# Fused LSTM and six attention layers on one core: the cell's tanh in PSUM, the norm's floor and LayerNorm's epsilon on GpSimd

### What is the reference?

```python
# LSTM step
a = xw_t + prev_h @ Wh
i, f, o = sigmoid(a[:, :H]), sigmoid(a[:, H:2*H]), sigmoid(a[:, 2*H:3*H]); g = tanh(a[:, 3*H:])
next_c = f * prev_c + i * g
next_h = o * tanh(next_c)

# each of 6 layers: 16 heads of 64, windows of 64 tokens
q, k, v = split(shift_tokens(x) @ Wqkv)
q = q / max(norm(q), 1e-12) * qs ; k = k / max(norm(k), 1e-12) * ks
q, k = rotary(q), rotary(k)
x = local_attention(q, k, v) @ Wo + x
xn = (s - mean(s)) / sqrt(var(s) + 1e-5) * g + b        # s = shift_tokens(x)
a, gate = split(xn @ W1 + b1)
x = a * gelu(gate) @ W2 + b2 + x
```

### What does the change do?

The cell's tanh is written to columns 256 to 259 of the PSUM bank of the gates, which TensorE fills in columns 0 to 255 only, and VectorE reads it there. The bank now lives through both stages of the program. The floor of the squared norms (4 a slot) and the add of LayerNorm's epsilon (1 a slot) leave VectorE's list, and GpSimd does each right ahead of the power that uses it. VectorE's second rotary add waits for a new semaphore that the rotary product raises.

```diff
+TCELL_AT = 256
 class Lstm:
-    def __init__(self, sb, sem):
+    def __init__(self, sb, sem, bank):
+        self.bank = bank
-        self.tcell = sb("tcell", [P, HC])
+        self.tcell = bank[:, TCELL_AT:TCELL_AT + HC]
     def act_cell(self, nc, act, t):
         act.wait_ge(self.cell_done, t + 1)
-        nc.scalar.activation(self.tcell[:, :], self.state[:, 4 * HC:5 * HC], ACT.Tanh, scale=0.5).then_inc(self.cell_tanh, 1)
+        nc.scalar.activation(self.tcell, self.state[:, 4 * HC:5 * HC], ACT.Tanh, scale=0.5).then_inc(self.cell_tanh, 1)
...
-        lstm = Lstm(sb, sem)
+        lstm = Lstm(sb, sem, ctx.enter_context(nc.psum_tensor("gates", [P, 512], F32)))
...
-        gates = pb("gates")
+        gates = lstm.bank
...
+        mul_done = Count(sem("mul_done"), 4)
...
                 def norm(y, c):
+                    sum_done.wait(pool, y, c + 1)
+                    hs = slice(8 * (c // 2), 8 * (c // 2) + 8)
+                    ss_in.inc(nc.gpsimd.tensor_scalar(ss[:, y.b, c, :], ss[:, y.b, c, :], NORM_FLOOR, None, ALU.max))
                     ss_in.wait(pool, y, c + 1)
-                    hs = slice(8 * (c // 2), 8 * (c // 2) + 8)
                     norm_in.inc(nc.gpsimd.tensor_tensor(qn[:, y.b, hs] if c % 2 == 0 else kn[:, hs], ss[:, y.b, c, :], power[:, 0:8], ALU.pow))
...
                 def rstd(x):
+                    aggr_done.wait(pool, x, 1)
+                    var_in.inc(nc.gpsimd.tensor_scalar(mv[:, 1:2], mv[:, 1:2], LN_EPS, None, ALU.add))
                     var_in.wait(pool, x, 1)
                     rstd_in.inc(nc.gpsimd.tensor_tensor(rsd[:, :], mv[:, 1:2], power[:, 0:1], ALU.pow))
...
-            nc.vector.memset(gates[:, :], 0.0).then_inc(bank_clear, 1)
+            nc.vector.memset(gates[:, 0:GM * QUAD], 0.0).then_inc(bank_clear, 1)
...
-                    nc.vector.tensor_tensor(heads(qk[:, c, :]), heads(raw[:, c, :]), tab.broadcast_to([P, 8, DHEAD]), ALU.mult)
+                    mul_done.inc(nc.vector.tensor_tensor(heads(qk[:, c, :]), heads(raw[:, c, :]), tab.broadcast_to([P, 8, DHEAD]), ALU.mult))
...
-                def rot_floor(y, c):
-                    sum_done.wait(dve, y, c + 1)
-                    ss_in.inc(nc.vector.tensor_scalar(ss[:, y.b, c, :], ss[:, y.b, c, :], NORM_FLOOR, None, ALU.max))
...
                 def fin_add(y, c):
+                    mul_done.wait(dve, y, c + 1)
                     turn_in.wait(dve, y, c + 1)
...
-                def var(x):
-                    aggr_done.wait(dve, x, 1)
-                    var_in.inc(nc.vector.tensor_scalar(mv[:, 1:2], mv[:, 1:2], LN_EPS, None, ALU.add))
```

More of the change, by code:

```diff
@@ L208, in dve_full @@
         dve.wait_ge(self.cell_tanh, t + 1)
-        nc.vector.scalar_tensor_tensor(self.word(t, 0), pairs(self.state[:, 0:HC]), 1.0, pairs(self.tcell[:, :]), ALU.add, ALU.mult).then_inc(self.h_full, 1)
+        nc.vector.scalar_tensor_tensor(self.word(t, 0), pairs(self.state[:, 0:HC]), 1.0, pairs(self.tcell), ALU.add, ALU.mult).then_inc(self.h_full, 1)
     def dve_rest(self, nc, dve, t):
@@ L273, in lstm_stage @@
         whp = lstm.whp
-        ps = [ctx.enter_context(nc.psum_tensor(f"gates{i}", [P, 512], F32)) for i in range(2)]
+        ps = [ctx.enter_context(nc.psum_tensor(f"sums{i}", [P, 512], F32)) for i in range(2)]
         pj = [ctx.enter_context(nc.psum_tensor(f"proj{i}", [P, 512], F32)) for i in range(2)]
@@ L1457, in rot_floor @@
                 @present
-                def rot_floor(y, c):
-                    sum_done.wait(dve, y, c + 1)
-                    ss_in.inc(nc.vector.tensor_scalar(ss[:, y.b, c, :], ss[:, y.b, c, :], NORM_FLOOR, None, ALU.max))
-                @present
                 def fin_add(y, c):
+                    mul_done.wait(dve, y, c + 1)
                     turn_in.wait(dve, y, c + 1)
@@ L1605, in slot @@
                     cell()
-                    rot_floor(y, 0)
                     h_full()
@@ L1617, in slot @@
                     h_full()
-                    rot_floor(y, 1)
                     h_rest()
@@ L1634, in slot @@
                     aggr(x)
-                    var(x)
                     gate_turn()
@@ L1656, in slot @@
                     gate_sum()
-                    rot_floor(y, 2)
                     uv()
-                    rot_floor(y, 3)
                     cell()
```

### Where does the old version spend its time?

The page is one execution under the profiler, slowest core; times in us unless marked ns, Lnnn a source line. Parts: engine busy times, 40 slices in busy tenths (PEclk is TensorE's granted clock), DMA queues, the critical chain, the costliest instruction groups (busy, mean ns, idle before and its releaser), DMA issues. The chain is left out here.

```text
span 4324.0 us, 141978 instructions
## 1 busy us (share of the span) xinstructions
PE 4118.2 (95%) x55996; PEld 2931.4 (68%) x55996; DVE 3380.0 (78%) x11907; ACT 2807.2 (65%) x8600; POOL 1587.3 (37%) x2159
## 2 busy tenths in 40 slices
PE   8997999999999999999999999999999999999997
PEld 6775666766667666676666666666666666666666
DVE  4445888888888888888888888888888888886664
ACT  3333667676676766767667666676666766767775
POOL 0002333433434333343333443343334434344443
PEclk6556999999999999999999999999999999999999
DMA  5001334334333433433433333343343333334341
GB/s 183 32 22 50 104 95 129 100 98 123 117 93 111 123 104 95 132 106 89 129 116 93 113 119 101 95 139 99 95 128 105 98 116 118 99 98 144 117 133 52
DMA packets 313608, 455.35 MB, mean 105 GB/s; under 512 B 213488, under 2 KB 241392, under 8 KB 299632
## 3 DMA queue, kind: packets, MB, share of 16 engines
q1 hardware_dynamic: 312944, 446.26, 34.0%
HBM read 380.01 MB, written 66.19 MB: 103 GB/s over the span
## 5 line engine op out<-in xcount | busy, mean ns | idle before, releaser
L917 PE MATMUL mm<-wqkv,xa 128*128 128x512 f32 x2304 | 1122.1, 609 | 0.0
L788 POOL TENSOR_TENSOR turned<-raw,rotl 128x256 f32<-128x256 f32 x768 | 587.1, 779 | 1127.3 <-issue 728.2
L175 PE MATMUL gates<-whp,hist 128*6 128x256 bf16 x21504 | 743.2, 273 | 75.7 <-DVE hist L217 70.6
L175 PEld LDWEIGHTS gates<-whp,hist 128*6 128x6 bf16 x21504 | 439.0, 85 | 420.2 <-DVE hist L217 313.7
L1230 ACT ACTIVATE pr<-st,nb,qn 128x128 f32<-128x128 f32 x1536 | 685.8, 461 | 51.8 <-DVE nb L1489 42.2
L917 PEld LDWEIGHTS mm<-wqkv,xa 128*128 128x128 f32 x2304 | 391.7, 190 | 352.9 <-issue 346.5
L190 DVE STREAM_TRANSPOSE turns<-gates 128x256 f32<-128x256 f32 x896 | 401.2, 448 | 124.5 <-PE gates L175 101.3
L182 ACT ACTIVATE state<-gsum 128x16 f32<-128x16 f32 x896 | 193.7, 216 | 464.5 <-DVE gsum L194 459.6
L186 ACT ACTIVATE tcell<-state 128x4 f32<-128x4 f32 x1032 | 211.8, 205 | 334.3 <-DVE state L204 334.1
L803 POOL COPY va<-vb 64x512 f32<-64x512 f32 x192 | 116.0, 608 | 797.2 <-ACT vb L1179 797.2
L796 POOL TENSOR_TENSOR qn<-ss,power 128x8 f32<-128x8 f32 x192 | 321.4, 1674 | 173.9 <-DVE ss L1460 165.6
(11 more groups left out here) (107 smaller groups left out, 8372.6 us busy)
## 6 DMA issues: line engine op xcount, KB each, us to landing
wqkv<-in_Wqkv SPq DMA_DIRECT2D x288, 512.0 KB, 4.4
w<-in_W SPq DMA_DIRECT2D x48, 1408.0 KB, 6.4
wo<-in_Wo SPq DMA_DIRECT2D x48, 1024.0 KB, 4.9
w<-in_W SPq DMA_DIRECT2D x48, 768.0 KB, 4.6
kT<-k_windows SPq DMA_DIRECT2D x96, 256.0 KB, 5.7
va<-v_windows SPq DMA_DIRECT2D x96, 256.0 KB, 5.7
k_windows<-kT SPq DMA_DIRECT2D x96, 256.0 KB, 4.2
v_windows<-vb SPq DMA_DIRECT2D x96, 256.0 KB, 4.5
```

Of the source, the lines that this page charges most:

```text
L175: last = nc.tensor.matmul(g[j * QUAD:j * QUAD + PARTS * BATCH, 0:GM * QUAD].rearrange("p (m c) -> p m c", c=QUAD), self.parts(t - 1, k), w ...
L788: ins = nc.gpsimd.tensor_tensor(dst[:, :, a, :], src[:, :, 1 - a, :], tab[:, :, a, :].broadcast_to([P, 8, HALF]), ALU.mult)
L917: ins = nc.tensor.matmul(mm[c % 2][:, :], shifted(xa, y.b, k), wqkv[:, c, k, :], start=(k == 1), stop=(k == 0))
```

### What were the times without the change?

| | |
|---|---|
| time, median of 3 runs | 4330.57 us (4326.21 to 4332.31) |
| the profiled execution | 4325.76 us, span 4324.0 us |
| TensorE matmul busy | 4118.2 us (95%) |
| VectorE busy | 3380.0 us (78%) |
| ScalarE busy | 2807.2 us (65%) |
| GpSimd busy | 1587.3 us (37%), 2159 instructions |
| granted TensorE clock over the span, mean | 0.954 |

### Faster or slower?

Slower: a run takes 0.63% more time than it did.

The kernel after takes 4358.45 us (4357.88 to 4362.34) against 4330.27 us before: the ratio is 1.0063, with a 95% interval of 1.0051 to 1.0075. It is 28 us slower. The two profiled executions lie further apart, 4362.34 and 4325.76 us.

A forecast was written before the change was run, and what follows sets the result against it. TensorE was taken to set the pace through most of the span, waiting longest for h's last word. 4330.6 + 14 + 2 - 2 = 4344 us; it predicted 4342 us, between 4312 and 4366, slower 0.48.

The forecast's parts named there:

- The main cause: GpSimd's queue at LayerNorm: the epsilon add ahead of the power delays power, rotary products, cell update and TensorE; +14 us.
- The size of the delay: Epsilon add with its handover on GpSimd: estimated 0.15 to 0.25 us, about 0.17 us in 84 slots, +14 us.
- The tanh: ScalarE's tanh write to PSUM and VectorE's read of it, taken as even: reductions of 684 ns from PSUM, 678 from SBUF.
- way to the other side: VectorE's stalls beside GpSimd vanish, step chain 0.15 us shorter at both waits of a slot: about 4308 us; faster 0.23.
- The slots without steps: Twelve slots with the add ahead of the power and a floor ahead of each norm in GpSimd's queue: about +2 us.
- The floors: VectorE loses 384 floors of 0.239 us, 91 us busy, mostly in the shadow of the tanh or TensorE's work.
- an earlier norm: Third rotary product on GpSimd moves forward, may collide with the chain of h; with the relief about -2 us net.

### Why was the prediction right in direction and too small in size?

It forecast 4342 us, in a range of 4312 to 4366, and slower as the likeliest; the measured time is 4358.45 us, slower by 0.63% (0.51% to 0.75%). The terms of its sum give 4344.6 us; no term stands for the 2.6 us down to 4342.

**The main cause, right.** The prediction said that the epsilon add would lengthen a queue on GpSimd (copy of v, add, power, two rotary products), that the cell update on VectorE stands still until the products end, and that TensorE waits for the h which follows. That is what costs the time. With the add alone moved to GpSimd the kernel took 4356.9 us (ratio 1.0072), and with the add alone put back on VectorE 4315.65 us (0.9977). The gap between the two LSTM steps around LayerNorm went from 4.038 to 4.455 us, 35.0 us over 84 slots. The two links were shown apart as well. Without the last of the products the cell update fell from 0.65 to 0.16 us and the kernel to 4320.87 us (ratio 0.9989), and with the copy of v behind the power and the products, no longer ahead of them, it took 4329.99 us (ratio 1.0016).

**The size of the delay, the step that failed.** The prediction took 0.15 to 0.25 us for the add with its handover, put 0.17 us into the sum, and got 14 us. Measured, the power starts 0.44 us later. The add runs for 0.23 us, close to the 0.20 us of a one-column copy that it was estimated from, and 0.09 us pass until the power, which depends on it, starts: 0.32 us for the add with its handover, so the 0.17 in the sum were less than the copy alone and left nothing for the handover. Two pieces were left out: 0.03 us by which the power itself is longer, and 0.12 us by which the add starts later behind the copy than the power did. That last part goes away when the floors stay on VectorE: with epsilon and tanh moved alone the gap was 4.337 us. The power before started 0.04 us ahead of the end of the copy in front of it; behind the add, on whose semaphore it waits, it starts 0.09 us after the end. That the total came no further off is luck in part: with the add alone moved the loss was 31 us where the sum had 14, and the tanh, which was put at nothing, gave 11 of them back. The two alone make 20 us; the other 8 of the measured 28 came only with the floors moved too.

**The tanh, wrong.** It was taken as even, from two VectorE reductions of equal length that read PSUM and SBUF. They say nothing of ScalarE's write, nor of what VectorE meets beside GpSimd. That was the step that failed here. Moved alone, the tanh gave 4314.69 us, a gain of 11 us (ratio 0.9975, 0.9964 to 0.9985). The tanh fell from 205 to 177 ns. In the LSTM stage, where this chain runs alone, the last of 136 tanhs began at 374.7 us and not at 378.5, 28 ns a step; the kernel with the tanh alone moved has 374.6. The h update had been stretched now and then; this is its line in the kernel before, for 350 to 3900 us (ns, least, median, most):

```profile
L209 DVE SCALAR_TENSOR_TENSOR hist<-state,tcell x908: 150/164/673, 350.2 to 3886.5; 128x4 f32<-128x4 f32 x182
```

and after, with one operand in PSUM:

```profile
L211 DVE SCALAR_TENSOR_TENSOR hist<-state,gates x900: 147/158/164, 351.8 to 3898.8; 128x4 f32<-128x4 f32 x180
```

The longest falls from 673 to 164 ns. Over the whole trace 60 of the 1032 h updates took more than 200 ns before, 14 us above 160 ns each in sum, and none with the tanh in PSUM. The prediction's way to the other side, 4308 us, was that VectorE's stalls beside GpSimd vanish, with the floors moved and this operand in PSUM, and that both waits of a slot get 0.15 us shorter. Of that the h update's stalls did vanish. The cell update's stall stayed at 0.65 us, and the gap around LayerNorm fell by 0.04 us with the tanh alone moved. Of the 11 us about 4 are the 28 ns in the 136 steps of the LSTM stage; how the rest divides between the shorter tanh and the stalls that are gone wasn't measured.

**The slots without steps.** +2 us were forecast, and their stretch went from 387.4 to 387.6 us. That doesn't settle it: the kernel with the copy of v put behind, whose twelve slots are those of the kernel after, took 385.3 us for the same stretch.

**The floors.** The prediction said that VectorE's relief of 91 us busy would hardly reach the end. With the epsilon on VectorE the kernel with the floors on GpSimd took 4315.65 us and the one with them on VectorE 4314.69 us: no difference. The reason given, that the floors lie in the shadow of other work, is not the whole of it. The prediction had also said that an earlier norm would move the third rotary product forward, where it may collide with the chain of h, and that happened. In the kernel after:

```profile
2014.73 0.24 POOL L799 TENSOR_SCALAR ss<-ss 128x8 f32<-128x8 f32 x1
2015.05 1.67 POOL L801 TENSOR_TENSOR qn<-ss,power 128x8 f32<-128x8 f32 x1
...
2016.68 0.73 POOL L791 TENSOR_TENSOR turned<-raw,rotl 128x256 f32<-128x256 f32 x1
...
2017.00 0.43 DVE L215 TENSOR_TENSOR hist<-hist 128x4 f32<-128x4 f32 x1
```

The second word of h takes 0.43 us beside the product; before, it took 0.16 to 0.17 us. The groups of the second and third word, before and after:

```profile
L213 DVE TENSOR_TENSOR hist<-hist 128x4 f32<-128x4 f32 x1032 | 169.8, 165 | 32.3
L217 DVE TENSOR_TENSOR hist<-hist 128x4 f32<-128x4 f32 x1032 | 204.1, 198 | 32.2
L215 DVE TENSOR_TENSOR hist<-hist 128x4 f32<-128x4 f32 x1032 | 192.4, 186 | 35.8
L219 DVE TENSOR_TENSOR hist<-hist 128x4 f32<-128x4 f32 x1032 | 238.1, 231 | 32.3
```

They are busy for 57 us more, and 230 of them take longer than 220 ns where 84 did, each beside a GpSimd instruction. It comes with the floors: with the epsilon back on VectorE there are 233, with the tanh alone moved 98, with the epsilon alone moved 84. So the floors took 91 us off VectorE and brought about 50 us of new stalls, on words that TensorE waits for. Whether the two cancel in the time wasn't tested. That the floors delay the add when it is on GpSimd too was not foreseen.

**Which of VectorE's instructions stall beside GpSimd.** VectorE's cell update reads two SBUF operands and ended in both traces as GpSimd's products ended; the h update lost its stalls when one of its operands went to PSUM. The Trainium skill, page "SBUF — State Buffer", section "Who interferes with whom", says that a VectorE instruction with two SBUF inputs contends with a GpSimd instruction that reads SBUF, and one with at most one SBUF input, outside the modes that use two ports, does not. The traces agree: 0.65 us for the cell update beside the products against 0.16 us without the second, and 673 ns against 164 ns at most for the h update.

**The tanh's time.** The tanh took 28 ns less with its output in PSUM. The Trainium skill, page "ScalarE: Activation LUTs", section "Step-by-step: what each stage is for", says that ScalarE reaches PSUM sooner than SBUF when there is a choice of destination. The traces agree for this size, 128x4: 205 ns against 177.

### What carries over to other kernels?

An instruction that leaves a busy engine isn't free on an idle one: look at what stands in the queue of the engine that takes it, and price the instruction, its handover to the dependent one behind it and everything after that in the queue. Look too at what the moved work does to the instructions of the engine it left: here the floors on GpSimd went with about 50 us of new stalls in the updates of h on VectorE. Here 0.15 us on VectorE, in the shadow of GpSimd's copy, became 0.44 us in the open on GpSimd, though GpSimd was busy for only 37% of the span. Judge the parts of a change one by one: this one hides a gain of 11 us behind a loss of about 31, and without the epsilon's move it is faster than the kernel before.

### What was not expected of the hardware?

- ScalarE's tanh on 128x4 took 177 ns with its output in PSUM and 205 ns with it in SBUF. At 128x512 no such gap shows: in the kernel before, an evacuation from PSUM to SBUF took 602 ns and a copy from SBUF to PSUM 603 ns, though these two differ in where they read as well.
- On GpSimd the add on 128x1 took 0.23 us and kept the power behind it 0.32 us away from the add's start. The power took 579 ns behind the add and 546 ns without it.
- With the floors on GpSimd as well, the add began 0.69 us after the start of the copy of v, and 0.58 us without them. The cause stays open.
- The cell update and the update of h's second and third words on 128x4 took 0.16 to 0.17 us alone and up to 0.67 and 0.74 us beside GpSimd in the kernel after, while the h update with an operand in PSUM stayed at 164 ns or less.
